# A fused adaLN attention and mixture-of-experts kernel: the opening stage in another order, with filler products on TensorE

## The edit

- GpSimd zeroes wst first and signals it by itself. TensorE starts with five products of these zeros (widths 256, 256, 256, 256 and 128 columns) into the bank of the first scores, before it waits for the modulation's input, and does one more of 128 columns behind the first modulation columns. Nothing reads what they write.
- The transposes of batch 0 wait for each of their four tiles, no longer for all.
- The transposes of batch 1 and ScalarE's ht of batch 1 move from before the loop to the end of half batch 0, behind its two score tiles and exps.
- On VectorE the low parts of the first q move in between the norm tiles of batch 1; the gate columns move behind the first row maximum; sa_c and the statistics of batch 2 move behind the second row maximum, and batch 2's mean and variance behind the low part of batch 1's ht.
- The transposes of wv_ga move from the end of half batch 0 into half batch 1, the product for the value rows from the end of half batch 1 into half batch 2; their evictions on ScalarE likewise.

```diff
--- before.py
+++ after.py
@@ -188,6 +188,8 @@
         stored_last = sem("stored_last")
 
         consts_ready = sem("consts_ready")
+        filler_ready = sem("filler_ready")
+        n0_tile_ready = sem("n0_tile_ready")
         silu_exp_ready = sem("silu_exp_ready")
         silu_steps = sem("silu_steps")
         modulation_mm = sem("modulation_mm")
@@ -291,7 +293,7 @@
                 load_x(b)
             sp.dma_start(w1_sb, w1).then_inc(w1_in, 16)
             sp.dma_start(w2_sb, w2).then_inc(w2_in, 16)
-            sp.wait_ge(consts_ready, 6)
+            sp.wait_ge(consts_ready, 5)
             for q in (0, 32, 64):
                 sp.dma_start(rb2_sb[q:q + E, :], rb2).then_inc(small_in, 16)
             sp.dma_start(rb_sb[:], router_b.to_broadcast([P, E])).then_inc(small_in, 16)
@@ -333,15 +335,15 @@
 
         @block.gpsimd
         def _(pool):
+            pool.memset(wst[:], 0.0).then_inc(filler_ready, 1)
             pool.memset(half[:], -0.5).then_inc(consts_ready, 1)
             pool.memset(ident[:], 0.0).then_inc(consts_ready, 1)
             for e in range(E):
                 i = pool.memset(order[:, e:e + 1], float(E - e))
             i.then_inc(consts_ready, 1)
-            pool.memset(wst[:], 0.0).then_inc(consts_ready, 1)
             pool.memset(rb2_sb[:], 0.0).then_inc(consts_ready, 1)
             pool.memset(euler[:], math.e).then_inc(consts_ready, 1)
-            pool.wait_ge(consts_ready, 6)
+            pool.wait_ge(consts_ready, 5)
             pool.affine_select(out=ident[:], in_=ident[:], compare_op=ALU.not_equal, fill=1.0, base=0,
                                pattern=[[-1, P]], channel_multiplier=1).then_inc(consts_ready, 1)
 
@@ -497,7 +499,6 @@
 
             ht_make(0)
             q_split_hi(0)
-            ht_make(1)
             for u in range(U + 1):
                 b, first = u // HB, u % HB == 0
                 for i in range(HT):
@@ -511,6 +512,9 @@
                         q_split_hi(b + 1)
                     if u < U:
                         exps(HT * u + i)
+                    if i == 0 and u == 2:
+                        act.wait_ge(vrow_mm, 1)
+                        act.activation(vrow[:], c_ps[:].rearrange("p (b d) -> p b d", b=B), ACT.Copy).then_inc(vrow_ready, 1)
                     if i == 0 and u == U - 2:
                         router_exp(0)
                 if u == U - 3:
@@ -518,11 +522,10 @@
                 if u >= 2:
                     c_evict(u - 2)
                 if u == 0:
+                    ht_make(1)
+                if u == 1:
                     act.wait_ge(wv_ga_transposed, 1)
                     act.activation(wvt_ga[:], o_ps[:].rearrange("p (b d) -> p b d", b=B), ACT.Copy).then_inc(wvt_ga_ready, 1)
-                if u == 1:
-                    act.wait_ge(vrow_mm, 1)
-                    act.activation(vrow[:], c_ps[:].rearrange("p (b d) -> p b d", b=B), ACT.Copy).then_inc(vrow_ready, 1)
                 if 2 <= u < U:
                     for e in range(NE * (u - 2) // (U - 2), NE * (u - 1) // (U - 2)):
                         weights_hi(e)
@@ -611,6 +614,8 @@
                 for t in range(t0, t1):
                     i = dve.tensor_scalar(n_sb[:, b, t], x_sb[:, b, t], mv[:, 0, b, t, 0:1], rstd[:, 0, b, t:t + 1],
                                           ALU.subtract, ALU.mult)
+                    if b == 0 and t < T - 1:
+                        i.then_inc(n0_tile_ready, 1)
                 if t1 == T:
                     i.then_inc(n_ready, 1)
 
@@ -748,33 +753,39 @@
 
             dve.wait_ge(modulation_mm, 2)
             dve.tensor_copy(cols[:, SB:GB + 1], t_ps[1][:, 0:4 * B].rearrange("p (m b) -> p m b", m=4)).then_inc(cols_ready, 1)
-            norm1(1, 0, 1)
+            norm1(1, 0, 2)
+            q_split_lo(0, 0)
+            norm1(1, 2, 3)
             dve.wait_ge(cols_ready, 2)
 
             dve.tensor_scalar(g_sign[:], cols[:, GA:GB + 1], 0.0, 2.0, ALU.is_ge, ALU.mult).then_inc(g_cols_steps, 1)
             dve.tensor_scalar(cb1[:], cols[:, CB], 1.0, None, ALU.add).then_inc(cols1_ready, 1)
-            norm1(1, 1, 2)
-            dve.wait_ge(g_cols_steps, 1)
-            dve.tensor_scalar(g_unit[:], g_sign[:], -1.0, None, ALU.add).then_inc(g_cols_steps, 1)
-            norm1(1, 2, 3)
-            dve.wait_ge(g_cols_steps, 2)
-            dve.tensor_tensor(g_abs[:], g_unit[:], cols[:, GA:GB + 1], ALU.mult).then_inc(g_cols_steps, 1)
+            q_split_lo(0, 1)
             norm1(1, 3, T)
-            dve.wait_ge(g_cols_steps, 3)
-            dve.scalar_tensor_tensor(g_cols[:], g_abs[:], 0.25, g_unit[:], ALU.max, ALU.mult).then_inc(g_cols_steps, 1)
-            q_split_lo(0, 0)
-            dve.wait_ge(x_in[2], 16)
-            layer_stats(0, 2, x_sb, stats1_ready, 0, T)
-            q_split_lo(0, 1)
-            dve.tensor_copy(sa_c[:], cols[:, SA, :, None].to_broadcast([P, B, P])).then_inc(sa_c_ready, 1)
-            dve.wait_ge(g_cols_steps, 4)
-            dve.tensor_scalar(gbb2[:], gb, sb2, None, ALU.mult).then_inc(g_cols_steps, 1)
-            layer_mean_var(0, 2, stats1_ready, mean_var1_ready, var_eps1_ready)
+
+            def gate_columns():
+
+                dve.wait_ge(g_cols_steps, 1)
+                dve.tensor_scalar(g_unit[:], g_sign[:], -1.0, None, ALU.add).then_inc(g_cols_steps, 1)
+                dve.wait_ge(g_cols_steps, 2)
+                dve.tensor_tensor(g_abs[:], g_unit[:], cols[:, GA:GB + 1], ALU.mult).then_inc(g_cols_steps, 1)
+                dve.wait_ge(g_cols_steps, 3)
+                dve.scalar_tensor_tensor(g_cols[:], g_abs[:], 0.25, g_unit[:], ALU.max, ALU.mult).then_inc(g_cols_steps, 1)
+
+            def value_rows():
+
+                dve.tensor_copy(sa_c[:], cols[:, SA, :, None].to_broadcast([P, B, P])).then_inc(sa_c_ready, 1)
+                dve.wait_ge(g_cols_steps, 4)
+                dve.tensor_scalar(gbb2[:], gb, sb2, None, ALU.mult).then_inc(g_cols_steps, 1)
 
             def set_up(u):
 
                 if u == 0:
+                    value_rows()
+                    dve.wait_ge(x_in[2], 16)
+                    layer_stats(0, 2, x_sb, stats1_ready, 0, T)
                     ht_split_lo(1)
+                    layer_mean_var(0, 2, stats1_ready, mean_var1_ready, var_eps1_ready)
                 if u == 3:
 
                     dve.wait_ge(small_in, 64)
@@ -794,6 +805,8 @@
                 b, first = u // HB, u % HB == 0
                 if u < U:
                     row_max(HT * u)
+                    if u == 0:
+                        gate_columns()
                     if u == U - 2:
                         router_logits(0)
                     if u == U - 1:
@@ -902,12 +915,15 @@
                 return pe.matmul(ps, lhs[1], rhs[0], start=False, stop=stop)
 
             def n_transposes(b):
-                pe.wait_ge(n_ready, b + 1)
                 if b == 0:
-                    pe.wait_ge(consts_ready, 7)
+                    pe.wait_ge(consts_ready, 6)
                 else:
                     pe.wait_ge(ht_ready, b)
                 for t in range(T):
+                    if b == 0 and t < T - 1:
+                        pe.wait_ge(n0_tile_ready, t + 1)
+                    else:
+                        pe.wait_ge(n_ready, b + 1)
                     i = pe.transpose(a_ps[:, t * P:(t + 1) * P], n_sb[:, b, t], ident[:])
                 i.then_inc(n_transposed, 1)
 
@@ -1002,14 +1018,22 @@
                     i = pe.matmul(ps[:, n * B:(n + 1) * B], wmod[:, IN_WMOD[m]], silu_s[:], start=True, stop=True)
                 i.then_inc(modulation_mm, 1)
 
+            def filler(widths):
+
+                zeros = wst[:].rearrange("p t n -> p (t n)")
+                for w in widths:
+                    pe.matmul(s_ps[0][:, 0:w], zeros[:, 0:P], zeros[:, 0:w], start=True, stop=True)
+
+            pe.wait_ge(filler_ready, 1)
+            filler((2 * P, 2 * P, 2 * P, 2 * P, P))
             pe.wait_ge(silu_steps, 3)
             modulation(t_ps[0], (SA, CA))
+            filler((P,))
             n_transposes(0)
             pe.wait_ge(late_in, 16)
             pe.matmul(q_ps[:, 0:D], wq, wk, start=True, stop=True).then_inc(g_ready, 1)
             modulation(t_ps[1], (SB, CB, GA, GB))
             q_project(0)
-            n_transposes(1)
             for u in range(U + 1):
                 b, first = u // HB, u % HB == 0
                 for i in range(HT):
@@ -1021,23 +1045,25 @@
                         p_transposes(HT * (u - 1) + i)
                     if i == 0 and not first and b + 1 < B:
                         q_project(b + 1)
+                    if i == 0 and u == 1:
+
+                        pe.wait_ge(wv_ga_ready, 1)
+                        for n in range(B):
+                            j = pe.transpose(o_ps[:, n * D:(n + 1) * D], wv_ga[:, n], ident[:])
+                        j.then_inc(wv_ga_transposed, 1)
+                    if i == 0 and u == 2:
+
+                        pe.wait_ge(wvt_ga_ready, 1)
```

(17 more changed lines are left out.)

## The program it belongs to

```python
mod = (silu(c) @ wmod).reshape(B, 6, 1, -1)
sa, ca, ga, sb, cb, gb = (mod[:, i] for i in range(6))
ga = (2 * (ga >= 0) - 1) * maximum(abs(ga), 0.25)      # gb likewise
h = layernorm(x) * (1 + ca) + sa
q, k, v = h @ Wq, h @ Wk, h @ Wv
x = x + ga * (softmax(q @ k.T / sqrt(128)) @ v)
h = layernorm(x) * (1 + cb) + sb
probs = softmax(h @ router_w + router_b)               # 8 experts, the top 2 keep their weight
shared = gelu(h @ sw1 + sb1) @ sw2 + sb2
mixed = sum over e of w[e] * (gelu(h @ rw1[e] + rb1[e]) @ rw2[e] + rb2[e])
x = x + gb * (shared + mixed)
```

## The kernel as it stood

| | us |
|---|---|
| median of 3 executions (179.05 to 179.26) | 179.2 |
| the profiled execution | 179.31 |
| its span | 177.3 |

### Profiler output for the unedited kernel

How to read it: one execution, slowest core, us unless ns; L and a number is a source line. 1 busy time by engine, 2 the same in 40 slices (tenths; PEclk the granted TensorE clock), 3 DMA queues, 4 the chain that set the end, 5 groups by cost and what they waited for, 6 DMA issues and landing times.

```text
span 177.3 us, 2933 instructions
## 1 busy us (share of the span) xinstructions
PE 161.1 (91%) x781; PEld 131.3 (74%) x781; DVE 148.9 (84%) x385; ACT 135.4 (76%) x255; POOL 61.1 (34%) x68
## 2 busy tenths in 40 slices
PE   0698999989987997699999999999999999999992
PEld 0586888878866884577688888888888888888860
DVE  2899766863899979979999999979999978889971
ACT  2137997998685758667799978889978789978852
POOL 3246595795899449287930000000000000000000
PEclk9999999999999999999999999999999999999999
DMA  6980000000000076000007601019310029210001
GB/s 183 390 338 0 0 4 0 2 0 4 0 2 0 7 254 221 0 0 2 0 12 259 207 16 47 0 46 302 134 40 21 0 52 328 101 59 0 2 0 59
DMA packets 6751, 13.71 MB, mean 77 GB/s; under 512 B 920, under 2 KB 1328, under 8 KB 6480
## 3 DMA queue, kind: packets, MB, share of 16 engines
q1 hardware_dynamic: 6736, 13.54, 22.3%
HBM read 12.42 MB, written 1.11 MB: 76 GB/s over the span
## 4 chain that ended last, share of the span: by engine, by line
PE 69%; DVE 17%; issue 5%; ACT 4%; POOL 2%; DMA 1%; DVEq 0%; ACTq 0%; POOLq 0%
PE bank L900 19%; PE bank L902 18%; PE bank L901 18%; PE bank L954 4%; DVE t_lo L849 3%; PE bank L941 2%; DVE stats L592 2%; DVE pt_sb L841 2%; DMA x_sb<-x 1%; PE bank L911 1%; DVE x_sb L646 1%; DVE is_top L677 1%; POOL rstd L350 1%; DVE chosen L677 1%; PE bank L997 1%
## 5 line engine op out<-in xcount | busy, mean ns | idle before, releaser
L539 ACT ACTIVATE p_sb<-bank,late_sb 128x512 f32<-128x512 f32 x72 | 49.2, 685 | 8.2 <-PE bank L902 7.3
L849 DVE TENSOR_TENSOR t_lo<-pt_sb,t_hi 128x512 fp32r<-128x512 f32 x64 | 46.8, 731 | 1.5 <-ACT t_hi L551 1.1
L551 ACT ACTIVATE t_hi<-pt_sb 128x512 fp32r<-128x512 f32 x64 | 40.1, 627 | 7.3 <-DVE pt_sb L841 7.2
L900 PE MATMUL bank<-t_hi,w_hi 128*128 128x512 f32 x72 | 29.6, 412 | 3.2 <-DVE t_lo L849 2.3
L900 PE MATMUL bank<-h_hi,w_hi 128*128 128x512 f32 x72 | 29.1, 404 | 0.0
L901 PE MATMUL bank<-h_lo,w_hi 128*128 128x512 f32 x72 | 28.5, 396 | 0.0
L902 PE MATMUL bank<-t_hi,w_lo 128*128 128x512 f32 x72 | 28.5, 396 | 0.0
L902 PE MATMUL bank<-h_hi,w_lo 128*128 128x512 f32 x72 | 28.4, 395 | 0.0
L901 PE MATMUL bank<-t_lo,w_hi 128*128 128x512 f32 x72 | 28.4, 394 | 0.0
L841 DVE TENSOR_TENSOR pt_sb<-p_sb,w_sb 128x512 f32<-128x512 f32 x32 | 22.1, 690 | 2.5 <-ACT p_sb L539 1.6
L841 DVE TENSOR_TENSOR pt_sb<-p_sb,wb_even 128x512 f32<-128x512 f32 x32 | 22.8, 711 | 1.7 <-ACT p_sb L539 1.7
(11 more groups left out here) (128 smaller groups left out, 277.9 us busy)
## 6 DMA issues: line engine op xcount, KB each, us to landing
wb_even<-wt_dram SPq DMA_DIRECT2D x16, 256.0 KB, 5.2
w_sb<-wt_dram SPq DMA_DIRECT2D x16, 256.0 KB, 4.7
w_sb<-w SPq DMA_DIRECT2D x2, 1152.0 KB, 8.2
x_sb<-x SPq DMA_DIRECT2D x4, 256.0 KB, 4.4
out<-x_sb SPq DMA_DIRECT2D x3, 256.0 KB, 2.0
early_sb<-early SPq DMA_DIRECT2D x1, 386.0 KB, 3.7
out<-x_sb SPq DMA_DIRECT2D x2, 128.0 KB, 1.7
late_sb<-late SPq DMA_DIRECT2D x1, 205.5 KB, 4.1
```

What stands on the lines that cost most here:

```text
L539: act.activation(act_sb[:, K % SL], hid_ps[K % AHEAD][:], ACT.Gelu, bias=b1[:, k // HC, k % HC:k % HC + 1]).then_inc(gelu_ready, 1)
L551: act.activation(t_hi[:, K % SL], src[:, K % SL], ACT.Copy).then_inc(t_hi_ready, 1)
L849: dve.tensor_tensor(t_lo[:, K % SL], src[:, K % SL], full(t_hi[:, K % SL]), ALU.subtract).then_inc(t_lo_ready, 1)
L900: pe.matmul(ps, lhs[0], rhs[0], start=start, stop=False)
```

## Forecast, written ahead of the run

TensorE, nearly all of the chain from the first projection to 30 us, was taken as the bound. Losses of 1.4 + 0.6 = 2.0 us on 179.2 gave 181.2 us, 8 times in 10 between 179.0 and 182.5.

## Measured

Slower: a run takes 2.1% more time than it did.

The changed kernel takes 183.06 us (median of 4 executions, 182.72 to 183.78) against 179.23 us before: 3.83 us more, a ratio of 1.021 with a 95% interval of 1.0171 to 1.0249. The forecast was 181.2 us, 179.0 to 182.5. The direction held, the size did not.

A forecast was written before the change was run, and what follows sets the result against it.

The forecast's parts named there:

- A new wait of TensorE in a full stretch moves the end: TensorE, busy for all of 20.40 to 30.00 us: any new wait inside that stretch moves the kernel's end.
- The fillers bring TensorE to its upper level before the first projection, so that the second row maximum ends near 14.8 us: Opening: faster TensorE puts the first row maximum at about 12.8 us (14.66 before), the second's end near 14.8 (16.05 before).
- ht of batch 1 behind the second exp delays the second projection: ScalarE makes ht of batch 1 at about 15.5 us instead of 13.38; second projection starts at about 17.8 instead of 17.43.
- Batch 2's transposes wait for GpSimd: GpSimd's rstd starts at about 18.3 us instead of 14.65, its steps end near 21.8; batch 2's transposes 1.4 us later.
- The value rows: First context product waits for the value rows; with the later wv_ga transposes (0.4 us) and some overlap, 0.6 us lost.
- The sum: At the first context product: 1.4 + 0.6 = 2.0 us later, with nothing idle to give it back before 30 us.
- The other side, that the 1.9 us won at the first row maximum survive in part: VectorE runs ht's low part by 16 us, batch 2's transposes do not wait: about 178.3 us; over 0.2% faster, chance 0.2.

## Looking back

### Why the prediction had the direction right and the size wrong

**Main cause.** The new order makes TensorE wait 1.78 us for ht of batch 1 and 1.37 us for the norm of batch 2, in a stretch where it had been nearly full, and puts the value rows between batch 2's transposes and the first context product. Nothing gives that time back: the first context product ends 3.67 us later (28.49 against 24.82 us), which is the whole growth of the span (3.7 us). Undone step by step, the 3.83 us fall into three parts:

| what was undone | time, us | part, us |
|---|---|---|
| nothing (the changed kernel) | 183.06 | |
| value rows back half a batch earlier | 181.49 | 1.57 |
| and batch 2's variance ahead of ht's low part | 180.92 | 0.57 |
| the rest down to the kernel before (179.23) | | 1.69 |

The spans of the profiled executions fall in the same steps: 181.0, 179.5, 178.9 and 177.3 us. The parts are rough in two ways. The kernel before took 179.23, 179.27 and 179.36 us beside the different runs, and up to about 0.25 us of the first part may come from TensorE's clock, which had risen sooner in that profiled execution, ahead of any value row. They also hold in this order only: with batch 2's variance moved ahead and the rows still late, the kernel took 183.26 us (182.28 to 184.54), no gain that can be told.

The last part is nearly all one move: when only the transposes and the ht of batch 1 were put behind the second exp in the old order, the kernel took 1.44 us more (180.80 against 179.36). Beside it, the kernel with rows and variance put back took 180.92 us, so all other moves, the later gate columns and statistics on VectorE among them, come to about 0.1 us together; they were not tried one by one. With the fillers and the waits per tile alone in the old order it took 179.01 us against 179.27, so there they cause no loss; the new order without fillers was not run.

**A new wait of TensorE in a full stretch moves the end: right.** The prediction argued from TensorE being busy for all of 20.40 to 30.00 us. The lag at the end of the first context product, 3.67 us, is still 3.7 us at the end of the span.

**The fillers bring TensorE to its upper level before the first projection, so that the second row maximum ends near 14.8 us: this step failed.** In the profiled execution of the changed kernel they raised the level (the second modulation products took 0.95 us instead of 1.71), but then TensorE had 0.26 us of work in 2.00 us while VectorE made batch 1's statistics, g and ht's low part. The granted clock was 0.59 in that stretch and 0.50 in the next, so the projection and both score tiles ran at the lower of the two levels, 1.2 GHz, and the second row maximum ended at 15.79 us. In three of six profiled executions with these fillers the second modulation products still took 1.71 us: the level had not risen by then. The prediction had seen that VectorE limits what a faster TensorE is worth, and did not ask what TensorE's idle time does to the level.

With three more fillers in that idle time, the profiled execution held the level: the second row maximum ended at 14.46 us, the steps from the second projection to the first context product came about 1.34 us sooner than in the changed kernel, and the span was 179.6 us, still 2.3 us more than before the change. Its time was 182.22 us, but other executions of that kernel took up to 184.92, with a median of 183.66, so what the held level is worth as a median is not shown.

**ht of batch 1 behind the second exp delays the second projection: right, undersized.** Forecast 17.8 us, measured 18.76, against 17.43 before. The 0.4 us forecast became 1.33 us, since the second row maximum, and the exp behind it, came about a microsecond later than forecast, behind score products at the lower level. In the execution that held the level the second projection started at 17.43 us, with no delay at all. The forecast sum had no term of its own for this move; made alone in the old order it cost 1.44 us.

**Batch 2's transposes wait for GpSimd: right in kind, wrong in weight.** They were forecast 1.4 us later, at about 21.8 us, and came 2.25 us later, at 22.63. The prediction made this the leading term. But the idle time of 1.37 us hides other lateness as long: with the variance moved ahead it vanished, and the context product gained only 0.29 us, because ScalarE and the value rows were just as late. It is worth 0.57 us once the rows are back. The critical chain ran over GpSimd, yet ScalarE got to ht of batch 2 only 0.24 us before the transposes released it.

**The value rows: this term was mis-sized.** The prediction counted 0.6 us for them together with the transposes of wv_ga, on the thought that some would overlap. Their product (0.89 us) now stands between batch 2's transposes and the first context product, which also waits for their eviction (0.60 us); between the two 1.18 us were added. Put back, the rows fill time in which TensorE stands idle anyway, and the kernel took 181.49 us, 1.57 us less.

**The sum.** Forecast 1.4 + 0.6 = 2.0 us at the start of the first context product; measured there 26.52 - 23.09 = 3.43 us, of which 2.25 us at batch 2's transposes and 1.18 us behind them. In the execution that held the level it was 25.18 - 23.09 = 2.09 us, close to the forecast, but of other parts: 0.91 us at the transposes (21.29 against 20.38), 0.5 us less than forecast, and the same 1.18 us behind them, 0.6 us more. The two errors cancel there, which is luck. So of the 1.43 us missed, 1.34 us go with the level in these executions.

**The other side, that the 1.9 us won at the first row maximum survive in part:** 1.1 us were won there (13.56 against 14.66 us), 0.26 us were left at the second, since VectorE waited 0.37 us for the slow score products (the gate columns between the two maxima were done by then), and nothing behind it.

### What to carry to other kernels

Where two engines hand each other work all the time, putting the first batch's results forward need not pay. Here the next batch's inputs were put back for them: the first row maximum came 1.1 us sooner and the second projection 1.33 us later. A wait that the chain shows is worth what the second latest input allows, so look at how long the other engines had been ready (0.24 us here) before pricing it. Where fillers are to raise TensorE's clock, look at what TensorE does right behind them: here it waited for VectorE, and the level was lost again.

### What the runs showed of the hardware that was not expected

The level that the fillers had raised was lost around the idle time ahead of the first projection. In the changed kernel TensorE had 0.26 us of work between 8.50 and 10.50 us, with the granted clock at 0.59, and by the chain of waits the last product of 384 columns of the first projection then took 0.32 us, as with no fillers at all, against 0.19 us in the execution in which three more zero products filled the gap.

The granted clock is not always to be had from the record. In the trace of the kernel before it reads 1.00 from 10.50 to 14.40 us, yet a score product of 512 columns takes 0.43 us there and 0.23 us at 20.82; the kernel with the fillers and waits per tile in the old order reads 0.50 over that same stretch. The durations decide. The Trainium skill's page "TensorE: Matmul & The Clock Gate", section "Seeing it yourself", warns that the clock events in traces have been seen to be unreliable on trn2. This trace agrees: 1.00 on record beside 0.43 us for the product.

The level rises at another time from execution to execution. In the changed kernel the last slow score product is the one at 14.44 us; with the value rows put back to their earlier places, which changes nothing on TensorE ahead of it, the second score tile ran fast from its second product on:

```profile
13.66 0.60 PE L912 MATMUL bank<-ht_hi,q_hi 128*128 128x512 f32 x1
14.11 0.39 PE L913 MATMUL bank<-ht_lo,q_hi 128*128 128x512 f32 x1
```

The Trainium skill's page "TensorE: Matmul & The Clock Gate", section "What's actually happening", says that the number of slow matmuls varies from run to run of one kernel. The two traces, of kernels that do the same on TensorE up to there, agree: 0.39 us here against 0.63 us for the same product (at 14.01 us) in the changed kernel.
